# All pairwise products of embedding fields on one core: four buffers of four fields in place of two of eight, with the stores on two queues

## The chip, the core and the metric

The kernel runs on one core of one Trainium2 chip. A core has VectorE (DVE), ScalarE (ACT), GpSimd (POOL), SyncE (SP) and TensorE, which this kernel does not use. Data goes between the chip's main memory and the core's SBUF by 16 DMA engines that all queues share. The metric is the device time of one execution in microseconds, lower is better: the median of three runs of the kernel before is 1273.18 us (1271.27 to 1275.37).

## The reference

The input has 2048 samples of 32 x 64 numbers in float32. For every sample the 64 columns of length 32 are multiplied with each other, element by element. The result is read anew as 32 matrices (the fields) of 64 x 64, and of each the part above the diagonal is kept:

```python
F, D = (32, 64)
x = inputs.reshape(-1, F, D)
xt = jnp.transpose(x, (0, 2, 1))
had = jnp.einsum('bhd,bmd->bhmd', xt, xt)
had = had.reshape(B, F, D, D)
iu, ju = jnp.triu_indices(D, k=1)
V = had[:, :, iu, ju]
return V.reshape(B, -1)
```

A triangle has 2016 numbers, so 16.78 MB go in and 2048 x 32 x 2016 x 4 bytes, 528.48 MB, come out. There is one multiplication per number written.

## The kernel before

The batch is cut into 16 tiles of 128 samples, one sample per partition. A tile is loaded whole into one of ten slots of `even_odd` (1 MB, 8192 bytes per partition). Its even halves are copied twice into one of two slots of `even_twice` in PSUM, so that a shifted row can be read in one piece; the program calls that doubling (`double`, lines 96 to 101).

The output of a tile is made in units of fields. A unit of `GROUP` = 8 fields fills one of `BUFFERS` = 2 buffers (`products0`, `products1`; 8 x 2016 numbers per partition, 64,512 bytes) and is then stored by one DMA. The first tile is cut finer at its start (`FIRST_GROUPS` = 2, 6, 8, 8, 8), so there are 5 + 15 x 4 = 65 units. DVE computes the upper rows of each field's triangle with 17 multiplications per unit (line 129), POOL the lower ones with 17 (line 154). The number of instructions per unit does not depend on how many fields the unit has; their length does.

Everything is written out straight, without loops on the chip, and each engine works through its own list in order:

- ACT issues the ten first loads (line 104), doubles tiles 0 and 1, and from then on, once DVE has finished a tile, doubles the tile two further on and issues the load that takes the slot of the finished tile (lines 110 to 119).
- DVE and POOL wait, ahead of each unit from the third on, until the store that used the same buffer has landed (lines 139 to 140 and 163 to 164), and then compute.
- SP waits for both halves of a unit and issues its store (lines 177 to 182).

Loads are thus in ScalarE's queue (q10 in the profile), stores in SyncE's (q1). The instruction queue (q14) brings the engines' programs.

Of the kernel before, what the change touches and what calls it, by code (L numbers as in the profile page):

```python
# [7 lines left out]

P = 128
SLOTS = 10  # L10
BUFFERS = 2
DOUBLED = 2
GROUP = 8
PAD = 8
DOUBLED_PAD = 32
FIRST_GROUPS = (2, 6, 8, 8, 8)


def interleaved(*runs):

    chains = []
    for r0, r1 in runs:
        chain = [(r0, 1)] if (r1 - r0) % 2 == 0 else []
        chain += [(i, 2) for i in range(r0 + len(chain), r1 - 1, 2)] + [(r1 - 1, 1)]
        chains.append(chain)
    steps, last = [], {}  # L30
    for n in range(max(len(chain) for chain in chains)):
        for which, chain in enumerate(chains):
            if n < len(chain):
                steps.append((*chain[n], last.get(which)))
                last[which] = len(steps) - 1
    return steps


def build(nc: bass.Bass, x_dram: bass.AP, out_dram: bass.AP):
# [4 lines left out]
    PAIRS = row_starts[-1]  # L44
    TILES = batch // P
# [5 lines left out]
    first_plan, f = [], 0  # L51
    for k in FIRST_GROUPS:
        first_plan.append((f, f + k))
        f += k
    plan = [(f, f + GROUP) for f in range(0, F, GROUP)]
    assert first_plan[-1][1] == F
    UNITS, FIRST_UNITS = len(plan), len(first_plan)

    upper = interleaved((0, D // 2 + 1), (D // 2 + 1, D))
    lower = interleaved((D, D + D // 2 + 1), (D + D // 2 + 1, ROWS))  # L60

    def first_unit(t):
        return 0 if t == 0 else FIRST_UNITS + (t - 1) * UNITS

    x_tiles = x_dram.rearrange("(t p) f two d -> t p (f two d)", p=P)
    out_tiles = out_dram.rearrange("(t p) n -> t p n", p=P)

    with ExitStack() as ctx:  # L68
# [4 lines left out]
        warm = ctx.enter_context(nc.sbuf_tensor("warm", [P, PAD], F32))  # L73
        products = [ctx.enter_context(nc.sbuf_tensor(f"products{b}", [P, GROUP * PAIRS], F32))
                    for b in range(BUFFERS)]

        sbuf_pads_set = ctx.enter_context(nc.semaphore("sbuf_pads_set"))
        psum_pads_set = ctx.enter_context(nc.semaphore("psum_pads_set"))
        x_loaded = [ctx.enter_context(nc.semaphore(f"x_loaded{s}")) for s in range(SLOTS)]
        act_warm = ctx.enter_context(nc.semaphore("act_warm"))  # L80
        even_doubled = ctx.enter_context(nc.semaphore("even_doubled"))
        upper_computed = ctx.enter_context(nc.semaphore("upper_computed"))
        lower_computed = ctx.enter_context(nc.semaphore("lower_computed"))
        unit_stored = [ctx.enter_context(nc.semaphore(f"unit_stored{b}")) for b in range(BUFFERS)]
        block = ctx.enter_context(nc.Block())

        def place(buffer, k, i, m):
            pitch = products[buffer].shape[1]
            return bass.AP(products[buffer], row_starts[i], [[pitch, P], [PAIRS, k], [ROWS - i, m], [1, ROWS - i]])

        @block.scalar
        def _(act):
            def load(t):
                act.dma_start(even_odd[:, t % SLOTS, 0:F * H], x_tiles[t]).then_inc(x_loaded[t % SLOTS], 16)  # L94

            def double(t):
                fields = even_odd[:, t % SLOTS, 0:F * H].rearrange("p (f two d) -> p f two d", two=2, d=D)
                even = fields[:, :, 0, :]
                twice = even_twice[:, t % DOUBLED, 0:F * W].rearrange("p (f w) -> p f w", w=W)
                nc.scalar.copy(twice[:, :, 0:D - 1], even[:, :, 1:D]).then_inc(even_doubled, 1)  # L100
                nc.scalar.copy(twice[:, :, D - 1:W], even).then_inc(even_doubled, 1)  # L101

            for t in range(SLOTS):
                load(t)

            act.wait_ge(sbuf_pads_set, 1)
            nc.scalar.copy(warm[:, :], even_odd[:, 0, F * H:F * H + PAD]).then_inc(act_warm, 1)  # L107

            act.wait_ge(psum_pads_set, DOUBLED)
            for t in range(TILES):  # L110
                act.wait_ge(x_loaded[t % SLOTS], 16 * (t // SLOTS + 1))
                if t >= DOUBLED:
                    act.wait_ge(upper_computed, len(upper) * first_unit(t - DOUBLED + 1))
                double(t)
                u = t - DOUBLED + SLOTS
                if t >= DOUBLED and u < TILES:

                    act.wait_ge(lower_computed, len(lower) * first_unit(t - DOUBLED + 1))
                    load(u)

        @block.vector
        def _(dve):
            def multiply(t, fields, buffer, i, m):
                k, slot = fields[1] - fields[0], t % SLOTS
                first = bass.AP(even_twice, (t % DOUBLED) * DOUBLED_STRIDE + fields[0] * W + i,
                                [[DOUBLED * DOUBLED_STRIDE, P], [W, k], [1, m], [1, ROWS - i]])
                second = bass.AP(even_odd, slot * STRIDE + i * H + i + 1,
                                 [[SLOTS * STRIDE, P], [0, k], [H + 1, m], [1, ROWS - i]])
                return nc.vector.tensor_tensor(place(buffer, k, i, m), first, second, MULT)  # L129
# [4 lines left out]
            for t in range(TILES):  # L134
                for n, fields in enumerate(first_plan if t == 0 else plan):
                    c = first_unit(t) + n
                    if n == 0:
                        dve.wait_ge(even_doubled, 2 * (t + 1))  # L138
                    if c >= BUFFERS:
                        dve.wait_ge(unit_stored[c % BUFFERS], 16 * (c // BUFFERS))  # L140
                    for i, m, follows in upper:
                        if follows is not None:
                            dve.wait_ge(upper_computed, len(upper) * c + follows + 1)
                        multiply(t, fields, c % BUFFERS, i, m).then_inc(upper_computed, 1)

        @block.gpsimd
        def _(pool):
# [10 lines left out]
            for t in range(TILES):  # L158
                for n, fields in enumerate(first_plan if t == 0 else plan):
                    c = first_unit(t) + n  # L160
                    if n == 0:
                        pool.wait_ge(x_loaded[t % SLOTS], 16 * (t // SLOTS + 1))
                    if c >= BUFFERS:
                        pool.wait_ge(unit_stored[c % BUFFERS], 16 * (c // BUFFERS))
# [4 lines left out]

        @block.sync  # L170
        def _(sp):
            def store(t, fields, buffer):
                f0, f1 = fields
                sp.dma_start(out_tiles[t][:, f0 * PAIRS:f1 * PAIRS],
                             products[buffer][:, 0:(f1 - f0) * PAIRS]).then_inc(unit_stored[buffer], 16)

            for t in range(TILES):
                for n, fields in enumerate(first_plan if t == 0 else plan):
                    c = first_unit(t) + n
                    sp.wait_ge(upper_computed, len(upper) * (c + 1))  # L180
                    sp.wait_ge(lower_computed, len(lower) * (c + 1))
                    store(t, fields, c % BUFFERS)
            total = first_unit(TILES)
            for b in range(BUFFERS):
                sp.wait_ge(unit_stored[b], 16 * len(range(b, total, BUFFERS)))
# [18 lines left out]
```

## Time and profile before

| | |
|---|---|
| median of three runs | 1273.18 us |
| the profiled execution | 1273.87 us |
| its span, first to last instruction | 1272.0 us |
| DMA over the span | 545.43 MB, mean 429 GB/s |
| DVE, POOL, ACT busy | 70%, 57%, 3% |
| DVE waits for stores | 342.5 us in 63 waits |
| POOL waits for stores | 508.8 us in 63 waits |
| a store of 8 fields, issue to landing, median | 24.0 us |

The span is counted on the chip; 1.87 us of the profiled execution lie around it. The share of a DMA queue is the time that its packets took, over 16 engines for the whole span or stretch. In a stretch, a packet is counted where it starts, so a full stretch can read a little over 100%. The chain of waits is followed back from the last instruction: each row is what the next one waited for, and the start of a DMA row is the time when the store was issued.

### The profile page before, as it was taken

How to read it: one execution, taken by the hardware profiler on the slowest of the kernel's cores; microseconds unless marked ns; L12 is line 12 of the kernel's file. 1: busy time of each engine (PE TensorE's matmuls, PEld its weight loads, DVE VectorE, ACT ScalarE, POOL GpSimd, SP SyncE). 2: the span in 40 equal slices, each digit the busy share in tenths (PEclk: the TensorE clock that was granted, in tenths of full speed). 3: DMA queues.
4: the chain of work that ended last, by engine and by line, in shares of the span. 5: the costliest groups of instructions: out<-in, count | busy, mean ns of one | idle time of the engine just before them, and what ended most of it. 6: DMA issues, size and time to landing. Idle time of an engine off the chain costs nothing.

```text
span 1272.0 us, 2471 instructions
## 1 busy us (share of the span) xinstructions
DVE 895.8 (70%) x1107; ACT 32.2 (3%) x34; POOL 730.9 (57%) x1110
## 2 busy tenths in 40 slices
DVE  6766858768586675866866866866866866866862
ACT  1000000000000000000000000000000000000000
POOL 6564746647466473655655654655655654755651
DMA  9999999999999999999999999999999999999998
GB/s 381 448 425 437 432 441 424 438 433 428 419 430 430 439 422 423 428 424 446 428 424 444 430 424 422 448 428 422 449 426 424 448 426 425 448 424 426 449 422 365
DMA packets 11684, 545.43 MB, mean 429 GB/s; under 512 B 1296, under 2 KB 1296, under 8 KB 1296
## 3 DMA queue, kind: packets, MB, share of 16 engines
q1 hardware_dynamic: 9360, 528.49, 96.2%
q10 hardware_dynamic: 2304, 16.78, 3.2%
q14 instruction: 20, 0.16, 0.0%
HBM read 16.78 MB, written 528.48 MB: 429 GB/s over the span
## 4 chain that ended last, share of the span: by engine, by line
DMA 62%; DVE 36%; ACTq 0%; issue 0%; ACT 0%; DVEq 0%
DMA out_dram<-products 62%; DVE products L129 36%; ACTq L94 0%; ACT even_twice L101 0%; ACT even_twice L100 0%; DVEq L68 0%; ACT warm L107 0%; ACT L107 0%; DVEq L138 0%
## 5 line engine op out<-in xcount | busy, mean ns | idle before, releaser
L129 DVE TENSOR_TENSOR products<-even_twice,even_odd 128x976 f32<-128x976 f32 (+18 forms) x1105 | 895.7, 887 | 351.0 <-DMA out_dram<-products 342.5
L154 POOL TENSOR_TENSOR products<-even_odd 128x112 f32<-128x112 f32 (+17 forms) x1105 | 730.5, 707 | 513.7 <-DMA out_dram<-products 508.8
L100 ACT COPY even_twice<-even_odd 128x992 f32<-128x992 f32 x16 | 15.8, 988 | 1058.8 <-DVE products L129 1058.8
L101 ACT COPY even_twice<-even_odd 128x1024 f32<-128x1024 f32 x16 | 16.1, 1009 | 0.0
L107 ACT ACT_TABLE_LOAD x1 | 1.3, 1283 | 6.0 <-issue 6.0
L132 DVE MEMSET even_twice<- 128x32 f32 x2 | 0.1, 85 | 0.8 <-PEq L197 0.8
L156 POOL MEMSET even_odd<- 128x80 f32 x1 | 0.2, 165 | 0.3 <-POOLq L197 0.3
L197 POOL MEMSET const-float32-0.0<- 128x1 f32 x1 | 0.1, 98 | 0.2 <-issue 0.2
L107 ACT COPY warm<-even_odd 128x8 f32<-128x8 f32 x1 | 0.2, 197 | 0.0
L197 POOL MEMSET const-uint8-127<- 128x1 uint8 x1 | 0.1, 102 | 0.0
L197 POOL MEMSET const-bfloat16-1.0<- 128x1 bf16 x1 | 0.1, 101 | 0.0
L197 POOL MEMSET const-float32-1.0<- 128x1 f32 x1 | 0.1, 98 | 0.0
## 6 DMA issues: line engine op xcount, KB each, us to landing
out_dram<-products SPq DMA_DIRECT2D x63, 8064.0 KB, 24.0
even_odd<-x_dram ACTq DMA_DIRECT2D x16, 1024.0 KB, 25.4
out_dram<-products SPq DMA_DIRECT2D x1, 6048.0 KB, 21.3
out_dram<-products SPq DMA_DIRECT2D x1, 2016.0 KB, 12.7
```

The lines of the kernel that those rows point to most:

```text
L100: nc.scalar.copy(twice[:, :, 0:D - 1], even[:, :, 1:D]).then_inc(even_doubled, 1)
L101: nc.scalar.copy(twice[:, :, D - 1:W], even).then_inc(even_doubled, 1)
L107: nc.scalar.copy(warm[:, :], even_odd[:, 0, F * H:F * H + PAD]).then_inc(act_warm, 1)
L129: return nc.vector.tensor_tensor(place(buffer, k, i, m), first, second, MULT)
L132: nc.vector.memset(even_twice[:, s, F * W:F * W + DOUBLED_PAD], 0.0).then_inc(psum_pads_set, 1)
L154: return nc.gpsimd.tensor_tensor(place(buffer, k, i, m), first, second, MULT)
L156: nc.gpsimd.memset(even_odd[:, :, F * H:STRIDE], 0.0).then_inc(sbuf_pads_set, 1)
L197: nc = bacc.Bacc("TRN2", target_bir_lowering=False, num_devices=1)
```

## The change

The buffers become four of four fields each (`BUFFERS` = 4, `GROUP` = 4), the same memory in all. The first tile starts with units of 2, 2 and then 4 fields. Units are numbered through the whole run; units with an even number are stored from SP's queue as before, those with an odd number from ACT's queue. ACT's list is written anew around that: per unit, with the doubling and the load of a tile ahead of the odd stores of the next tile.

```diff
--- before.py
+++ after.py
@@ -8,12 +8,12 @@
 
 P = 128
 SLOTS = 10
-BUFFERS = 2
+BUFFERS = 4
 DOUBLED = 2
-GROUP = 8
+GROUP = 4
 PAD = 8
 DOUBLED_PAD = 32
-FIRST_GROUPS = (2, 6, 8, 8, 8)
+FIRST_GROUPS = (2, 2, 4, 4, 4, 4, 4, 4, 4)
 
 
 def interleaved(*runs):
@@ -88,6 +88,11 @@
             pitch = products[buffer].shape[1]
             return bass.AP(products[buffer], row_starts[i], [[pitch, P], [PAIRS, k], [ROWS - i, m], [1, ROWS - i]])
 
+        def store(engine, t, fields, buffer):
+            f0, f1 = fields
+            engine.dma_start(out_tiles[t][:, f0 * PAIRS:f1 * PAIRS],
+                             products[buffer][:, 0:(f1 - f0) * PAIRS]).then_inc(unit_stored[buffer], 16)
+
         @block.scalar
         def _(act):
             def load(t):
@@ -107,16 +112,25 @@
             nc.scalar.copy(warm[:, :], even_odd[:, 0, F * H:F * H + PAD]).then_inc(act_warm, 1)
 
             act.wait_ge(psum_pads_set, DOUBLED)
-            for t in range(TILES):
-                act.wait_ge(x_loaded[t % SLOTS], 16 * (t // SLOTS + 1))
-                if t >= DOUBLED:
-                    act.wait_ge(upper_computed, len(upper) * first_unit(t - DOUBLED + 1))
+            for t in range(DOUBLED):
+                act.wait_ge(x_loaded[t], 16)
                 double(t)
-                u = t - DOUBLED + SLOTS
-                if t >= DOUBLED and u < TILES:
-
-                    act.wait_ge(lower_computed, len(lower) * first_unit(t - DOUBLED + 1))
-                    load(u)
+            for t in range(TILES):
+                for n, fields in enumerate(first_plan if t == 0 else plan):
+                    c = first_unit(t) + n
+                    if t > 0 and n == 0:
+
+                        act.wait_ge(upper_computed, len(upper) * c)
+                        act.wait_ge(lower_computed, len(lower) * c)
+                        if t - 1 + SLOTS < TILES:
+                            load(t - 1 + SLOTS)
+                        if t - 1 + DOUBLED < TILES:
+                            act.wait_ge(x_loaded[(t - 1 + DOUBLED) % SLOTS], 16 * ((t - 1 + DOUBLED) // SLOTS + 1))
+                            double(t - 1 + DOUBLED)
+                    if c % 2 == 1:
+                        act.wait_ge(upper_computed, len(upper) * (c + 1))
+                        act.wait_ge(lower_computed, len(lower) * (c + 1))
+                        store(act, t, fields, c % BUFFERS)
 
         @block.vector
         def _(dve):
@@ -169,17 +183,13 @@
 
         @block.sync
         def _(sp):
-            def store(t, fields, buffer):
-                f0, f1 = fields
-                sp.dma_start(out_tiles[t][:, f0 * PAIRS:f1 * PAIRS],
-                             products[buffer][:, 0:(f1 - f0) * PAIRS]).then_inc(unit_stored[buffer], 16)
-
-            for t in range(TILES):
-                for n, fields in enumerate(first_plan if t == 0 else plan):
-                    c = first_unit(t) + n
-                    sp.wait_ge(upper_computed, len(upper) * (c + 1))
-                    sp.wait_ge(lower_computed, len(lower) * (c + 1))
-                    store(t, fields, c % BUFFERS)
+            for t in range(TILES):
+                for n, fields in enumerate(first_plan if t == 0 else plan):
+                    c = first_unit(t) + n
+                    if c % 2 == 0:
+                        sp.wait_ge(upper_computed, len(upper) * (c + 1))
+                        sp.wait_ge(lower_computed, len(lower) * (c + 1))
+                        store(sp, t, fields, c % BUFFERS)
             total = first_unit(TILES)
             for b in range(BUFFERS):
                 sp.wait_ge(unit_stored[b], 16 * len(range(b, total, BUFFERS)))
```

On ACT, this is what stands behind the first doubling in the list before (`even_twice<-even_odd` are the two copies of a doubling, `even_odd<-x_dram` is a load):

```order
L100 COPY even_twice<-even_odd 128x32x31 [waits x_loaded1]
L101 COPY even_twice<-even_odd 128x32x32
L100 COPY even_twice<-even_odd 128x32x31 [waits upper_computed,x_loaded2]
L101 COPY even_twice<-even_odd 128x32x32
L94 DMA even_odd<-x_dram 128x2048 [waits lower_computed]
L100 COPY even_twice<-even_odd 128x32x31 [waits upper_computed,x_loaded3]
L101 COPY even_twice<-even_odd 128x32x32
L94 DMA even_odd<-x_dram 128x2048 [waits lower_computed]
```

and this is the same place now (`out_dram<-products` is a store, 128x4032 of two fields and 128x8064 of four):

```order
L105 COPY even_twice<-even_odd 128x32x31 [waits x_loaded1]
L106 COPY even_twice<-even_odd 128x32x32
L93 DMA out_dram<-products1 128x4032 [waits lower_computed,upper_computed]
L93 DMA out_dram<-products3 128x8064 [waits lower_computed,upper_computed]
L93 DMA out_dram<-products1 128x8064 [waits lower_computed,upper_computed]
L93 DMA out_dram<-products3 128x8064 [waits lower_computed,upper_computed]
L99 DMA even_odd<-x_dram 128x2048 [waits lower_computed,upper_computed]
L105 COPY even_twice<-even_odd 128x32x31 [waits x_loaded2]
L106 COPY even_twice<-even_odd 128x32x32
L93 DMA out_dram<-products1 128x8064 [waits lower_computed,upper_computed]
```

Each tile's doubling and load now have stores ahead of them and behind them in one list: four odd stores to a tile after the first. The load no longer stands behind the doubling but ahead of it. Each store waits for both DVE and POOL.

On DVE, this is the end of a unit and the start of the next in the list before, in the first tile (128x8x126 is eight fields of 126 products):

```order
L129 TENSOR_TENSOR products1<-even_twice,even_odd 128x8x32 [waits upper_computed]
L129 TENSOR_TENSOR products1<-even_twice,even_odd 128x8x47 [waits upper_computed]
L129 TENSOR_TENSOR products0<-even_twice,even_odd 128x8x126 [waits unit_stored0]
L129 TENSOR_TENSOR products0<-even_twice,even_odd 128x8x92
L129 TENSOR_TENSOR products0<-even_twice,even_odd 128x8x122 [waits upper_computed]
L129 TENSOR_TENSOR products0<-even_twice,even_odd 128x8x88 [waits upper_computed]
```

and this is such a place now:

```order
L143 TENSOR_TENSOR products3<-even_twice,even_odd 128x4x32 [waits upper_computed]
L143 TENSOR_TENSOR products3<-even_twice,even_odd 128x4x47 [waits upper_computed]
L143 TENSOR_TENSOR products0<-even_twice,even_odd 128x4x126 [waits unit_stored0]
L143 TENSOR_TENSOR products0<-even_twice,even_odd 128x4x92
L143 TENSOR_TENSOR products0<-even_twice,even_odd 128x4x122 [waits upper_computed]
L143 TENSOR_TENSOR products0<-even_twice,even_odd 128x4x88 [waits upper_computed]
```

The 17 instructions of a unit are the same but half as long, and there are twice as many units. The wait at a unit's start is for the store four units back, where it was for the one two units back.

## Rows read from the trace of the kernel before

**Rows 1.** The page, busy time, share and instructions of each engine.
```profile
DVE 895.8 (70%) x1107; ACT 32.2 (3%) x34; POOL 730.9 (57%) x1110
```
**Rows 2.** The page, DMA queues: packets, MB, share of 16 engines' span.
```profile
q1 hardware_dynamic: 9360, 528.49, 96.2%
q10 hardware_dynamic: 2304, 16.78, 3.2%
q14 instruction: 20, 0.16, 0.0%
```
**Rows 3.** The chain of waits: start us, length us, what.
```profile
9.42 4.40 DVE products L129 x17
13.83 12.74 DMA out_dram<-products
...
479.81 28.12 DMA out_dram<-products
521.97 23.94 DMA out_dram<-products
...
621.92 13.99 DVE products L129 x17
635.93 24.56 DMA out_dram<-products
...
674.52 23.97 DMA out_dram<-products
...
712.52 23.96 DMA out_dram<-products
...
750.51 24.94 DMA out_dram<-products
...
789.48 23.96 DMA out_dram<-products
...
903.45 24.73 DMA out_dram<-products
...
942.21 23.97 DMA out_dram<-products
...
1056.19 24.81 DMA out_dram<-products
...
1095.03 23.96 DMA out_dram<-products
...
1171.02 24.64 DMA out_dram<-products
...
1209.68 23.96 DMA out_dram<-products
```
**Rows 4.** DMA queues in stretches: 674.52:712.52, 635.93:674.52 (two rows), 750.51:789.48.
```profile
q1 hardware_dynamic: 288, 16.52, 100.5%
...
q1 hardware_dynamic: 288, 16.52, 99.2%
q14 instruction: 1, 0.01, 0.1%
...
q14 instruction: 3, 0.02, 0.2%
```
**Rows 5.** Stretches at the end: length, engines' busy us, PEclk, DMA share, GB/s.
```profile
1266.00:1267.00 1.00, 0.00 (x0) 0.00 (x0) 0.00 (x0) 1.00 0.30 129
1267.00:1268.00 1.00, 0.00 (x0) 0.00 (x0) 0.00 (x0) 1.00 0.16 65
1268.00:1269.00 1.00, 0.00 (x0) 0.00 (x0) 0.00 (x0) 1.00 0.15 65
```
**Rows 6.** DMA queues in two stretches: stores 15:24, then loads 3:13.
```profile
q1 hardware_dynamic: 101, 1.63, 42.2%
...
q10 hardware_dynamic: 575, 4.19, 100.0%
```
**Rows 7.** Instructions in order of time, POOL's first two units: start us, us.
```profile
5.78 13.69 POOL L154 TENSOR_TENSOR products<-even_odd 128x124 f32<-128x124 f32 x34 [4.88 <-DMA even_odd<-x_dram]
```
**Rows 8.** DMA queues, 20:44, both at work.
```profile
q1 hardware_dynamic: 241, 7.76, 74.9%
q10 hardware_dynamic: 356, 2.65, 26.1%
```

More of the change, by code:

```diff
@@ L109, in _ @@
             act.wait_ge(psum_pads_set, DOUBLED)
+            for t in range(DOUBLED):
+                act.wait_ge(x_loaded[t], 16)
+                double(t)
             for t in range(TILES):
-                act.wait_ge(x_loaded[t % SLOTS], 16 * (t // SLOTS + 1))
-                if t >= DOUBLED:
-                    act.wait_ge(upper_computed, len(upper) * first_unit(t - DOUBLED + 1))
-                double(t)
-                u = t - DOUBLED + SLOTS
-                if t >= DOUBLED and u < TILES:
-                    act.wait_ge(lower_computed, len(lower) * first_unit(t - DOUBLED + 1))
-                    load(u)
+                for n, fields in enumerate(first_plan if t == 0 else plan):
[12 more added lines that the diff above has]
+                        store(act, t, fields, c % BUFFERS)
         @block.vector
```

## The prediction, made before the changed kernel ran

> **What bounds the kernel now.** I read the page's busy times first, then its DMA queues, the chain of waits, and the DMA in chosen stretches. No compute engine is near full: VectorE (DVE) 70%, GpSimd (POOL) 57%, ScalarE (ACT) 3% [rows 1]. The queues of stores (q1) and loads (q10) together fill 96.2 + 3.2 = 99.4% of the 16 DMA engines' span [rows 2]. The chain of waits looks different: it alternates 13.99 us of DVE work with about 23.97 us of store, as if the two-buffer round trip set the pace [rows 3]. It does not. A quiet pair of units lasts 674.52 to 712.52, 38.00 us, and moves 16.52 MB, 435 GB/s; in that stretch q1 alone covers 100.5% of the engines' time [rows 3, 4] (a packet counts where it starts, so a little over 100 is full). Each store takes 38.00/2 = 19.0 us of transfer; the other 5 us of its 23.97 it stands behind the store before it. So the bound is the DMA engines.
>
> More exactly, it is the slowest one of the 16. A store has landed only when all have done their part. At the end of the run the stretches of 1 us show packets starting on two engines, one and one (0.30, 0.16 and 0.15 of 16 us are 4.8, 2.6 and 2.4 us, and a store's packet takes 2.39 us, below) [rows 5]. The last starts after 1268, while most engines started their last one before 1266: one engine trails by up to about 3 us, and the program waits for it.
>
> What makes it trail can be read too. From 560 us on no load is left, and most pairs of units last 38.0 us, but five last longer: 38.59 (from 635.93), 38.97 (750.51), 38.76 (903.45), 38.84 (1056.19) and 38.66 (1171.02) [rows 3]. The longer ones contain packets of q14, the instruction queue: one from 635.93, three from 750.51; the quiet pair has none [rows 4]. The whole span has 20, 0.16 MB, so 8 KB each [rows 2]. One such packet is 0.1% of 16 engines over 38.59 us, 0.3 to 0.9 us on the one engine that carries it. That is the size of the pair's excess, 0.60 us; meanwhile q1 falls from 100.5% to 99.2%, as the others wait for the delayed engine [rows 4].
>
> **The change part by part.** Bytes stay the same, and so do the 16 loads. The stores go from 65 to 9 + 15 x 8 = 129.
>
> Instruction fetches. DVE issues 65 x 17 = 1105 products now and 129 x 17 = 2193 after; POOL doubles likewise. The five events lie (1171.02 - 635.93)/4 = 133.8 us apart, 7.04 units of 19.0 us, or 120 products per engine: 9.2 events in the run before, 18.3 after. The mean excess over 37.99 us is (0.60 + 0.98 + 0.77 + 0.85 + 0.67)/5 = 0.774 us. So 9.1 x 0.774 = 7.0 us more. Bounds: 0, if a second store queue gives the engine work while a fetch is under way, and 9.1 x 0.98 = 8.9 us. I take 7.0: all five events show it, and a queue full of stores did not hide it in any.
>
> Smaller packets. A store is 128 packets, one per partition, each half as long now. From 15 to 24 us q1 has only the first, small store: 101 packets, 1.63 MB, 42.2% of 16 x 9 us, 601.7 ns for 16,128 bytes. The quiet pair gives 100.5% of 16 x 38.00 us over 256 packets, 2386.9 ns for 64,512 bytes [rows 4, 6]. The straight line through both leaves 6.6 ns per packet whatever its length. 64 more stores are 64 x 128/16 = 512 more packets per engine: 3.4 us. The loads alone (3 to 13 us: 4.19 MB or 511 data packets of 8 KB fill 16 x 10 us, 313 ns each) [rows 6] would put the fixed part at 11.5 ns and the sum at 5.9 us; the other bound is 0, as the shares are rounded. I take 3.4, from stores themselves. The 16 completion writes per store (288 packets = 2 x (128 + 16)) have no time of their own in any row; I leave them at 0.
>
> A whole fixed cost per store is the thing to fear here, since there are 64 more. The rows leave no room for one: two stores take 38.00 us at a full engine share [rows 3, 4]. The Trainium skill (DMA: Bandwidth & Descriptors, Anatomy of one DMA) puts the fixed cost of a transfer at about 2.0 us beside bytes over 436 GB/s; added up one after another that would make 64 x 2.0 = 128 us, an estimate, and 1402 us in all. The trace disagrees for stores that stand in a queue: with the next one behind, 19.0 us is all that 8.26 MB cost.
>
> Compute. A DVE unit takes 4.40 us for two fields and 13.99 for eight [rows 3], so 1.20 + 1.60 per field: 7.6 us for four. POOL takes 13.69 us for two and six fields together [rows 7] and 730.9/65 = 11.2 per unit [rows 1]; by the same kind of line four fields take 6.9. The transfer takes 9.5. Both stay hidden, with 1.9 us to spare per unit; DVE rises to 2 x 4.40 + 127 x 7.6 = 974 us, 76%. The cover grows in another way: with four buffers, up to three stores (28 us) are outstanding while one unit is computed. If both stores in flight land together, two units in a row take 15.2 us, while 19 us of stores are still queued. No engine should run dry.
>
> ScalarE's list. Its load and its doubling now stand between odd stores, and each odd store waits behind them. At a tile's start it issues a load, copies for 2 us, and only then waits for a unit that takes DVE 7.6 us. The store is not late. The doubled data is for the next tile, eight units ahead. Cost 0.
>
> Queue order at the start. The first odd store stands in q10 behind ten loads. A load is 16.78 MB/16 = 1.05 MB [rows 2]. The store of unit 0 leaves at the same 13.83 [rows 3], units 2 and 4 go by q1. Ten loads and units 0 and 2 are 10.5 + 2.1 + 4.1 MB, 38 us at 435 GB/s, so the loads are through at about 40 us. Unit 1 then takes 4.7 us, or 9.5 beside unit 4, and unit 5, which needs its buffer, may wait until 45 to 50 us, with most of stores 3 and 4 (19 us) still to move. Cost 0.
>
> **Sum.** The profiled execution took 1273.87 us (span 1272.0 and 1.87 around it), 0.69 over the median of the runs. 7.0 + 3.4 = 10.4 makes 1284.3 on it, and 1283.6 against the median of 1273.18: slower by 0.8%.
>
> **The rivals.**
> No change: the second queue fills the gaps that a fetch makes, and only some of the packet cost is left, 0 to 3.4 us: 1273 to 1276.6, say 1275. [...] Against: the delayed engine had stores queued now, too, and lost 0.6 us or more every time. The Trainium skill (DMA: Bandwidth & Descriptors, Issuing engines are not separate DMA queues) says that issuing from several engines saves only issue time; by that alone the change of queue is worth nothing, and what is left is the size of the units.
>
> Faster: today the delay of one engine makes the other 15 wait, because with two buffers nothing further is ready for them. With four they run ahead. If successive delays fall on different engines, they no longer add up. It could give back the 9.2 x 0.774 = 7.1 us of today's fetches. Of a load's excess, at most 42.16 - 37.99 = 4.17 us (from 479.81) [rows 3] less its bytes, 16.78 MB/16 at 435 GB/s or 2.41 us, six later loads could give back 6 x 1.76 = 10.6 us. With 3.4 us of packets the time is between 1259 and 1270, say 1267. It decides where no single engine carries most of the delays. Against: at the end one engine trails alone [rows 5], so it collects them, and its work is not shortened by others running ahead.
>
> A price for sharing: two store queues on one engine disturb each other, as a load in q10 disturbs the stores. That load cost 1.76 us over its bytes; less a fetch of 0.77 it is 0.99, and for 64 odd stores 63 us, 1347 in all. Against: from 20 to 44 us q1 holds 74.9% and q10 26.1% of the engines' time, 101% together [rows 8], so sharing leaves no idle time.
>
> **How the numbers follow.** A measurement of this kernel tells 0.3% (3.8 us) from no change. Forecast 0.64, sharing 0.06, no change 0.18, faster 0.12. Slower is 0.64 + 0.06 = 0.70. The forecast's own range is 1277 (the fetches half hidden) to 1288 (both upper bounds, 8.9 + 5.9). The range for 8 in 10 takes in the case of no change and the weak end of the faster one, 1268, and goes to 1291 above, for a small cost of sharing.
>
> **What would show it.** q14 has about 38 packets instead of 20, and the excess comes with them. q1 and q10 together still fill 99% or more, with some 9,200 more packets. DVE is near 974 us and POOL near 880. Stores take 27 to 31 us from issue to landing (four buffers are 38 us of transfers, less 7.6 of compute). Idle times of DVE still end on stores. At the end a single engine trails, by more than before. The forecast is wrong if the fetches double and the time does not rise, if q1 and q10 fall under 98%, or if DVE stops waiting for stores.

## The result, and the profile after

The changed kernel takes 1283.03 us (median of six runs, 1281.94 to 1285.84), the kernel before 1273.18. The ratio is 1.0081, with a 95% interval of 1.0069 to 1.0093: 0.8% slower. The forecast was 1283.6.

The page of the changed kernel, its busy times, DMA queues (packets, MB, share of 16 engines' span) and stores from issue to landing:

```profile
DVE 968.7 (75%) x2195; ACT 32.3 (3%) x34; POOL 887.7 (69%) x2198
...
q10 hardware_dynamic: 11520, 278.96, 50.8%
q1 hardware_dynamic: 9360, 266.31, 48.5%
q14 instruction: 37, 0.30, 0.1%
...
out_dram<-products SPq DMA_DIRECT2D x64, 4032.0 KB, 30.4
out_dram<-products ACTq DMA_DIRECT2D x63, 4032.0 KB, 30.7
```

The compute engines stay far from full (before: 70% and 57% [rows 1]). q1 and q10 together still fill 99.3% of the DMA engines' span, with 9,216 more packets in all: 11,520 + 9,360 against 9,360 + 2,304 [rows 2]. q14 has 37 packets where it had 20. A store now takes 30.4 us from issue to landing, though it is half as large: it stands behind or beside two others.

The chain of waits (start, length, what), from 603.86 us on, where no load is left:

```profile
603.86 31.20 DMA out_dram<-products
...
642.70 30.41 DMA out_dram<-products
...
680.74 31.21 DMA out_dram<-products
...
719.59 30.39 DMA out_dram<-products
...
757.62 31.22 DMA out_dram<-products
```

Four units of four fields take 38.84, 38.04, 38.85 and 38.03 us in turn; the pair of eight-field units before took 37.99 when quiet and 38.76 on the mean of the five others [rows 3]. The DMA queues in the first two of these stretches, 603.86 to 642.70:

```profile
q10 hardware_dynamic: 293, 8.42, 50.5%
q1 hardware_dynamic: 288, 8.26, 49.5%
q14 instruction: 2, 0.02, 0.1%
```

and 642.70 to 680.74:

```profile
q1 hardware_dynamic: 288, 8.26, 50.5%
q10 hardware_dynamic: 283, 8.10, 49.5%
```

The longer stretch has the two instruction packets, the shorter one has none, as before [rows 4]. The excess of such a stretch is 38.84 - 38.04 = 0.80 us, the same size as before (0.77). It now comes in nine of the sixteen stretches from 603.86 to 1219.87; before, it came in five of the seventeen pairs from 559.93 to 1209.68.

The end of the run in stretches of 1 us, the last of 2 us (length, busy us of DVE, ACT and POOL, PEclk, DMA share, GB/s):

```profile
1275.00:1276.00 1.00, 0.00 (x0) 0.00 (x0) 0.00 (x0) 1.00 0.08 32
1276.00:1277.00 1.00, 0.00 (x0) 0.00 (x0) 0.00 (x0) 1.00 0.22 97
...
1278.00:1279.00 1.00, 0.00 (x0) 0.00 (x0) 0.00 (x0) 1.00 0.15 65
...
1280.00:1281.00 1.00, 0.00 (x0) 0.00 (x0) 0.00 (x0) 1.00 0.08 32
...
1282.00:1284.00 2.00, 0.00 (x0) 0.00 (x0) 0.00 (x0) 1.00 0.04 16
```

Before, packets still started on two engines, one and one in the last 3 us in which anything started [rows 5]. Now the thin part begins at 1274 and the last packet starts between 1282 and 1283, about 9 us later; in most of these microseconds one to three packets of 1.2 us start. The DMA engines that are done early wait longer for the last one.

### The profile page after: what moved, and what is told of

The parts are those of the page before. It is cut to its first block, busy times and chain, and to the rows that moved or that the text cites. A ratio compares the mean times of both kernels' runs of the same rounds, so it can differ in the third digit from the quotient of the medians.

```text
span 1284.0 us, 4777 instructions
## 1 busy us (share of the span) xinstructions
DVE 968.7 (75%) x2195; ACT 32.3 (3%) x34; POOL 887.7 (69%) x2198
## 3 DMA queue, kind: packets, MB, share of 16 engines
q10 hardware_dynamic: 11520, 278.96, 50.8%
q1 hardware_dynamic: 9360, 266.31, 48.5%
## 4 chain that ended last, share of the span: by engine, by line
DMA 66%; DVE 31%; ACTq 0%; issue 0%; ACT 0%; DVEq 0%
DMA out_dram<-products 66%; DVE products L143 31%; ACTq L99 0%; ACT even_twice L106 0%; ACT even_twice L105 0%; DVEq L68 0%; ACT warm L112 0%; ACT L112 0%; DVEq L152 0%
## 5 line engine op out<-in xcount | busy, mean ns | idle before, releaser
L143 DVE TENSOR_TENSOR products<-even_twice,even_odd 128x368 f32<-128x368 f32 (+17 forms) x2193 | 968.6, 524 | 288.3 <-DMA out_dram<-products 265.9
L168 POOL TENSOR_TENSOR products<-even_odd 128x56 f32<-128x56 f32 (+16 forms) x2193 | 887.3, 448 | 369.1 <-DMA out_dram<-products 364.3
L112 ACT ACT_TABLE_LOAD x1 | 1.3, 1283 | 5.9 <-issue 5.9
## 6 DMA issues: line engine op xcount, KB each, us to landing
out_dram<-products SPq DMA_DIRECT2D x64, 4032.0 KB, 30.4
out_dram<-products ACTq DMA_DIRECT2D x63, 4032.0 KB, 30.7
out_dram<-products ACTq DMA_DIRECT2D x1, 2016.0 KB, 39.4
```

What stands on the lines that cost most here:

```text
L168: return nc.gpsimd.tensor_tensor(place(buffer, k, i, m), first, second, MULT)
```

## The experiments

Each kernel is compared with the kernel before on the same chip. Four ran to divide the change into its parts. The quarter stores ran first, then the three others. The code is shown in excerpts.

### The size of the units alone

Four buffers of four fields, all stores from SyncE's queue:

```diff
-BUFFERS = 2
+BUFFERS = 4
-GROUP = 8
+GROUP = 4
-FIRST_GROUPS = (2, 6, 8, 8, 8)
+FIRST_GROUPS = (2, 2, 4, 4, 4, 4, 4, 4, 4)
```

> Four buffers of four fields, all stores from SyncE's queue, ScalarE's list as before: the size of the units alone. Theory: nearly the whole slowdown, 1281 to 1285 us, as instructions and packets are those of the changed kernel. Rival (the queues are what costs): near 1273 us.

Measured: 1281.87 us (1281.70 to 1282.01, five runs), ratio 1.0071 (1.0058 to 1.0084). Nearly the whole slowdown is here, without the second queue. Its page has the packets and fetches of the changed kernel:

```profile
q1 hardware_dynamic: 18576, 528.49, 96.0%
q10 hardware_dynamic: 2304, 16.78, 3.2%
q14 instruction: 37, 0.30, 0.1%
...
out_dram<-products SPq DMA_DIRECT2D x127, 4032.0 KB, 31.0
```

The form of the loss is another, however. The chain of waits of this kernel:

```profile
591.98 30.97 DMA out_dram<-products
...
630.59 30.99 DMA out_dram<-products
...
669.21 30.99 DMA out_dram<-products
```

Four units take 38.61, 38.62 and (up to 707.84) 38.63 us. The first and the third of these stretches have two instruction packets, the second has none. So here the loss of about 0.6 us is in every stretch, with a fetch or without. The end of the run (two stretches of 1 us):

```profile
1267.00:1268.00 1.00, 0.00 (x0) 0.00 (x0) 0.00 (x0) 1.00 0.31 129
...
1277.00:1278.00 1.00, 0.00 (x0) 0.00 (x0) 0.00 (x0) 1.00 0.07 32
```

Most engines have started their last packet by 1267 us (before: by 1266 [rows 5]), but the last packet starts about 10 us after that.

### The queue split alone

The changed kernel's code with two buffers of eight:

```diff
-BUFFERS = 4
+BUFFERS = 2
-GROUP = 4
+GROUP = 8
-FIRST_GROUPS = (2, 2, 4, 4, 4, 4, 4, 4, 4)
+FIRST_GROUPS = (2, 6, 8, 8, 8)
```

> Two buffers of eight fields as before, but odd units stored from ScalarE's queue: the number of instructions and of packets is that of the kernel before. Theory (the cost is fetches and packets, the second queue costs nothing): within 3 us of before, 1271 to 1276 us. Rival (two store queues disturb each other): the part of the slowdown that belongs to the queues shows here, 1279 us or more. Rival (the second queue hides the fetches): faster than before by up to 7 us.

Measured: 1293.72 us (1292.73 to 1293.82), ratio 1.0162 (1.0148 to 1.0176), 21 us slower than before. The theory, which said 0, missed. The rival that two store queues disturb each other, 1279 us or more, came true; it had named no mechanism. The page counts as many instructions and packets as before, so neither explains it. The instructions in order of time (start, length, engine, line):

```profile
602.57 39.26 SPq L93 DMA_DIRECT2D out_dram<-products  x2
610.74 13.98 DVE L143 TENSOR_TENSOR products<-even_twice,even_odd 128x1008 f32<-128x1008 f32 x17 [8.20 <-DMA out_dram<-products]
...
624.75 0.34 ACTq L93 DMA_DIRECT2D out_dram<-products  x1
627.50 13.98 DVE L143 TENSOR_TENSOR products<-even_twice,even_odd 128x1008 f32<-128x1008 f32 x17 [2.78 <-DMA out_dram<-products]
...
649.73 13.98 DVE L143 TENSOR_TENSOR products<-even_twice,even_odd 128x1008 f32<-128x1008 f32 x17 [8.25 <-DMA out_dram<-products]
```

A store leaves SyncE's queue at 602.57. Until 610.7 the store before it, from ScalarE's queue, is still under way, and the two share the engines. Only then does DVE get a buffer; its unit is done at 624.72, and the next store leaves at 624.75. At 627.5 the store from SyncE's queue has landed, 2.7 us later. In the kernel before, a store leaves 23.97 - 19.0 = 5.0 us ahead of the landing that precedes its own. The landings have become uneven too: 610.7, 627.5 and then 649.7 (16.8 and 22.2 us apart, where it was 19.0). The DMA queues from 602.57 to 641.50:

```profile
q10 hardware_dynamic: 144, 8.26, 49.5%
q1 hardware_dynamic: 144, 8.26, 49.0%
q14 instruction: 1, 0.01, 0.0%
```

Together 98.5%, where the quiet pair before had 100.5% [rows 4], and the pair takes 38.93 us instead of 37.99.

The single packet records of the trace show why the landing at 610.7 is late. A store ends on each engine with a small completion write. Of this store, from ScalarE's queue, 14 engines write theirs from 605.8 to 606.1 us. The two engines that trail finish its data at 607.7 and 607.9, then carry one packet of the younger store, from SyncE's queue, and write the completion only behind it, at 610.1 and 610.2. From 600 us on all 18 stores of ScalarE's queue have this: the last completion comes 2.4 us, one packet, after the last data. Stores of SyncE's queue do not have it. The Trainium skill (DMA: Bandwidth & Descriptors, Queues, rings and completion order) says that a DMA engine takes packets from its queues in turn. That fits the stores of ScalarE's queue; why those of SyncE's are spared is open.

What follows is idle time: 14 engines are done with the store from SyncE's queue at 624.9 to 625.2, and the first packet of the next store starts at 625.6. Idle time is not all. By the page the packets of q1 and q10 took 98.7% of 1290.8 us, 1274 us, against 99.4% of 1272.0, 1264 us, before. So the engines were idle for about 9 us more, and the same packets took about 10 us longer. Why they take longer is open.

### Smaller packets alone

Units of eight as before, computed by the same instructions, each stored by `PIECES` DMAs in a row on SyncE's queue (2 for the half stores, 4 for the quarter stores); the waits for a buffer count all of them:

```diff
-                sp.dma_start(out_tiles[t][:, f0 * PAIRS:f1 * PAIRS],
-                             products[buffer][:, 0:(f1 - f0) * PAIRS]).then_inc(unit_stored[buffer], 16)
+                size = (f1 - f0) * PAIRS // PIECES
+                for k in range(PIECES):
+                    at = f0 * PAIRS + k * size
+                    sp.dma_start(out_tiles[t][:, at:at + size],
+                                 products[buffer][:, k * size:(k + 1) * size]).then_inc(unit_stored[buffer], 16)
```

> The kernel before, each unit of eight fields computed by the same 17 instructions per engine, but stored by two DMAs of four fields each on the same queue: packets and stores as in the changed kernel, instructions as before. Theory: 512 more packets per DMA engine at 6.6 ns, plus 3.4 us; from the quarter stores, which cost 16.7 us for 1560 packets (10.7 ns each), plus 5.5 us: 1275 to 1278 us, q14 still near 20 packets. Rival (a fixed cost per store, not hidden in a queue): far more, 64 x 2 us would be 1400 us. Rival (fetches are all of it): 1272 us.

Measured: 1275.68 us (1274.97 to 1276.65, ten runs) beside 1272.62, ratio 1.0023 (1.0014 to 1.0033). The kernel has 130 stores, 65 more than before. That is 3.06 us for 520 more packets per engine, 5.9 ns each, and the prediction's term was 3.4 us. The queues of its page:

```profile
q1 hardware_dynamic: 18720, 528.49, 96.6%
...
q14 instruction: 20, 0.16, 0.0%
```

About as many store packets as in the changed kernel (18,720 against 129 x 144 = 18,576), but 20 fetches. At the end of this kernel most engines have started their last packet by 1269 us, and the last packet starts before 1272: the engine that ends last trails far less than with small units.

> The same with four DMAs of two fields per unit: 195 more stores than before, 1560 more packets per DMA engine. Theory (a constant cost per packet, 6.6 ns): three times the cost of the half stores, plus 10.3 us, 1283.5 us. If the cost per packet were that of the loads (11.5 ns): plus 18 us, 1291 us. If packets cost nothing: 1273 us.

Measured: 1288.49 us (1288.14 to 1288.61, four runs), ratio 1.0128 (1.0113 to 1.0144), 16.7 us slower where a constant price asked for 10.3. Its q1:

```profile
q1 hardware_dynamic: 37440, 528.50, 96.9%
```

The first 520 packets cost 3.06 us, the next 1040 cost 13.6. So the price of a packet grows as the packets get shorter, 5.9 ns at 32 KB and 10.7 on the mean down to 16 KB. The time is not spent waiting for SyncE, which now issues four DMAs per unit: q1 and q10 together fill 96.9 + 3.2 = 100.1% of the engines' span. The straight line through two sizes in the prediction does not hold for smaller ones; why is open.

### Longer programs alone

The kernel before, with a tiny memset after each product, on DVE and on POOL (POOL's has the same form):

```diff
                         multiply(t, fields, c % BUFFERS, i, m).then_inc(upper_computed, 1)
+                        if extras >= 16:
+                            dve.wait_ge(extra_done, extras - 15)
+                        nc.vector.memset(extra[:, extras % 16 * 4:extras % 16 * 4 + 4], 0.0).then_inc(extra_done, 1)
+                        extras += 1
```

> The kernel before (two buffers of eight, whole stores, one queue) with one tiny memset after each of the 1105 products of DVE and of the 1105 of POOL: the two programs are twice as long, as in the changed kernel, and the units, packets and stores are those of before. DVE's unit grows to about 15 us, still under a store's 19. Theory (the fetches are what lies between half stores, 1275.68, and small units, 1281.87, 6.2 us): 37 or so packets of q14 and plus 5 to 8 us, 1277 to 1280 us. Rival (the 6.2 us belong to the size of the units and not to the fetches): 1271 to 1274 us with the 37 packets. If it goes over 1281 us, DVE's longer unit has uncovered the store's landing, and the DMA engines show idle time in the quiet part.

Measured: 1278.98 us (1278.62 to 1278.99, five runs) beside 1272.31, ratio 1.0050 (1.0036 to 1.0064): 6.7 us for programs twice as long. From its page, the queues and the added instructions:

```profile
q1 hardware_dynamic: 9360, 528.49, 96.0%
...
q14 instruction: 36, 0.29, 0.1%
...
L181 POOL MEMSET pool_extra<- 128x4 f32 x1105 | 114.8, 104 | 0.0
L152 DVE MEMSET extra<- 128x4 f32 x1105 | 68.5, 62 | 0.0
```

The stores and their packets are those of before [rows 2]; q14 has 36 packets. The units have their old size. So the length of the programs costs about what the prediction's term of 7.0 us said, and what lies between half stores and small units (6.2 us). The run does not tell the fetches from the memsets themselves. There is no result for the memsets on DVE alone or on POOL alone.

The form of that cost was not what I had read, however. The chain of waits of this kernel:

```profile
905.67 24.26 DMA out_dram<-products
...
944.18 24.31 DMA out_dram<-products
...
982.74 24.25 DMA out_dram<-products
```

and q1 from 905.67 to 944.18, a stretch with no instruction packet in it:

```profile
q1 hardware_dynamic: 288, 16.52, 99.4%
```

Both stretches take 38.5 us, 38.51 without a fetch and 38.56 with two. From 790 us on every pair is like that. With two buffers, then, the loss is no longer a pulse of 0.77 us at each fetch, but a loss in every pair of units, with q1 at 99.4%. q1 at 99.4%, under the 100.5% of a quiet pair [rows 4], says that some engines are idle in it. A likely reading is that the early ones wait at every store for the next to be issued, as the trailing one holds the buffer.

The packet records say more about the trailing engine. They name no DMA engine, but each packet starts within a few ns of the end of the one before it on its engine, so the packets can be strung together backwards from the last one. In the kernel before, from 575 us on, the engine that ends last carried 5 of the 12 instruction packets, one for each longer pair, and its store packets took 2380 ns (median). Here the engine that ends last carried one of 20. From 725 us on its store packets took about 2413 ns (median), where the median of all is 2386. With 16 packets per pair, 16 x 0.033 = 0.53 us is the loss of a pair. So the loss late in this run is not fetches on the engine that the run waits for, but longer packets on it. What makes them longer is open.

The same on ACT alone, which has over 1000 us of idle time:

```diff
                 double(t)
+                for k in range(69):
+                    if extras >= 16:
+                        act.wait_ge(extra_done, extras - 15)
+                    nc.scalar.copy(extra[:, extras % 16 * 8:extras % 16 * 8 + 8], warm[:, :]).then_inc(extra_done, 1)
+                    extras += 1
```

> The same with 69 tiny copies per tile on ACT (1104 of them), an engine that has over 1000 us of idle time, so no computation is made later. Theory: the fetches still take DMA time, though ACT waits for nothing; if they fall on an engine that does not trail, 9 x 0.6 = 5.4 us less its lead of up to 3 us, plus 0 to 3 us, 1273 to 1276 us; on the trailing one plus 5 to 7. Rival (a fetch costs only where the engine that computes waits for its program): no change at all, 1272 to 1273 us, and no longer pairs of units in the trace.

Measured: 1276.52 us (1274.58 to 1277.62, seven runs) beside 1272.07, ratio 1.0030 (1.0019 to 1.0041). Its page:

```profile
DVE 895.9 (70%) x1107; ACT 141.5 (11%) x1138; POOL 730.6 (57%) x1110
...
q14 instruction: 28, 0.23, 0.0%
```

ACT has 1104 more instructions, q14 has 28 packets, DVE and POOL are as before, and the kernel is about 3.8 us slower by the ratio (2.4 to 5.2), 4.5 by the medians. The rival, that a fetch costs only where the engine that computes waits for it, falls: nothing on ACT is late. The measured value lies between the two ranges that were stated for the fetches on the trailing DMA engine and on another. The packet records, strung together as above, speak against fetches on the trailing one late in the run: from 676 us on it carried one of 12, and its store packets took 2394 to 2404 ns in most stretches, as with the memsets. As there, the fetches are not told from the copies themselves.

### The changed kernel once more

> The changed kernel once more beside the others, to set its distance to the small units on one queue (1281.87 us): 1281 to 1284 us. Its queue split is worth 0 to 2 us by the theory, which has four buffers cover the later landings that cost 21 us with two buffers.

Measured: 1283.41 us (1282.28 to 1285.88, six runs) beside 1272.07, ratio 1.0086 (1.0073 to 1.0098). Beside small units on one queue (1281.87) the split of the queues is worth 1.2 to 1.5 us more. The intervals of the ratios overlap, but 11 of the 12 runs of the changed kernel lie above all five of the other. The traces say where such a difference can come from. From 250 to 570 us, while loads still run, the changed kernel:

```profile
250.00:570.00 320.00, 236.40 (x536) 7.37 (x8) 216.29 (x532) 1.00 1.00 423
```

and small units on one queue:

```profile
250.00:570.00 320.00, 246.25 (x553) 7.73 (x8) 225.04 (x553) 1.00 1.00 432
```

423 GB/s against 432 (before: 429 in the same stretch). The chain of waits of the changed kernel there:

```profile
405.50 7.85 DVE products L143 x18
413.37 43.65 DMA out_dram<-products
457.05 29.68 DVE products L143 x67
```

An odd store issued at 413.37 lands after 43.65 us, where the median is 30.7. It stands in q10 behind the load that ACT issued ahead of it. DVE needs its buffer and waits; then four units follow each other in 29.68 us. The DMA share in two stretches of 1 us soon after:

```profile
463.00:464.00 1.00, 1.00 (x3) 0.00 (x0) 1.00 (x5) 1.00 0.45 194
464.00:465.00 1.00, 1.00 (x4) 0.00 (x0) 1.00 (x4) 1.00 0.16 65
```

0.45 and 0.16: for about 1 us most DMA engines have nothing to do. This happened three times in the load phase of the profiled execution, for about 2.7 us in all; small units on one queue have nothing like it. The kernel before has three such gaps too, 2.1 us in all. Over 320 us, 423 GB/s instead of 432 are about 6 us of transfer, more than the 1.2 to 1.5 us: much of it falls on engines that are ahead (most start their last packet by 1274 us, with small units on one queue by 1267), and the run ends with those that trail.

## Why the prediction came out as it did

The bound. Right: the DMA engines set the time, and no wait of DVE does. From 570 to 1260 us the two store queues of the changed kernel hold 100.2% of the engines' time (before, q1 held 100.0%), so nothing waits there any more, and the time does not fall.

Instruction fetches, 7.0 us of the sum. The size came out: longer programs alone cost 6.7 us, and small units cost 6.2 us more than half stores. The step that reads this as a pulse that one engine pays at each fetch holds in the quiet part of the kernel before and of the changed one, where the fetch stretches are 0.80 us longer. It does not hold in small units on one queue, which have nearly the whole slowdown, nor in the kernel with longer programs: there every late stretch was slow, with a fetch or without, and with longer programs the engine that the run waits for carried one fetch of 20. So the runs show that the length of the programs costs this much; that it is paid by fetches is shown in part only.

Smaller packets, 3.4 us. Confirmed: 3.06 (1.8 to 4.2 by the interval). The constant price behind it is wrong below 32 KB.

The sum of the two parts measured alone is 6.7 + 3.1 = 9.8 us; the changed kernel is 9.9 to 11.3 us slower than before. That the forecast of 1283.6 lies within 1 us of 1283.03 and 1283.41 is in part luck: the price of the queue split was missing in it, and its two terms were 0.3 us each too high.

Compute. Right: 968.7 us of DVE against 974, and 887.7 of POOL against about 880, both hidden.

ScalarE's list and the queue order, at cost 0. This step missed. At the start, unit 1 was to land at 45 to 50 us; it was issued at 18.07 and took 39.4, so 57.5. That cost no DMA time, as stores 3 and 4 were there. Each of the six later loads, which I had not looked at, does the same again: the odd store behind it lands 38 to 44 us after its issue, and after three of them the engines go idle for about 1 us. DVE's waits for a doubled tile also rose, from 8.5 to 22.4 us. I had asked whether ACT issues the store late, not when a store in a queue behind a load lands. The queue split costs 1.2 to 1.5 us in all, small enough to leave the sum standing.

The rival of sharing, at 0.06. Its argument against was that two queues keep the DMA engines full. With four buffers that is true (100.2% from 570 to 1260 us); with two it is not (98.7% of the span). Sharing delays the landing of the stores in ScalarE's queue, and with two buffers the split cost 21 us. With the four buffers of the same change it cost 1.2 to 1.5. The prediction kept the rival small for a reason that does not exclude it.

The rival of a faster kernel, at 0.12. Its mechanism came true: with four buffers and one queue the early engines run ahead. It bought nothing, for the reason given: the trailing engine is not shortened, and it trails by more at the end (a thin part of about 10 us with small units on one queue, of 3 us before).

The fixed cost per store. The Trainium skill (DMA: Bandwidth & Descriptors, Anatomy of one DMA) has about 2.0 us for each transfer, fitted on transfers that GpSimd issues; the stores here are issued by SyncE. For 65 more stores in one queue the runs have 3.06 us together, 47 ns each. Where the next store is already queued, no fixed cost of that size shows.

## What to carry to other kernels

Where the DMA engines are full, count more than data: packets, and the length of the programs. Cutting units in two doubled the programs, and that cost twice as much as the shorter packets. Two queues are not a free second lane: here a store in the second landed later, behind a load or beside the other store, and only spare buffers hid most of it.

## What the runs showed of the hardware that was not expected

Instructions on an engine that is idle most of the time cost time: 1104 tiny copies on ACT made the kernel 3.8 us slower while DVE and POOL did the same work in the same time. With longer programs one DMA engine carried its store packets in 2413 ns instead of 2380, and the run waited for it. Moving every second store to another queue, with the same bytes, packets and instructions, cost 21 us with two buffers; on the engines that trail, the completion write of each store in ScalarE's queue stood behind one 2.4 us packet of the other queue. And the price of a store's packet was 5.9 ns at 32 KB, but 13 ns for each further one on the way from 32 to 16 KB.
